# One graph-attention kernel, two tiles' handling moved: three tiles' n by dot products, row tile 0's scores in 768 and 256 columns, its exponent in halves, the GpSimd masks released two minima later

## The edit

The n of tile 5 joins those of 6 and 7 as a dot product on DVE. ACT makes row tile 0's leaky sums of columns 512 to 767 as soon as the n of tile 5 is spread, and those of columns 768 to 1023 after all are. DVE takes row tile 0's minimum in pieces of 768 and 256 columns, and copies `h2T` of tile 7 after both instead of between them. The exponent of row tile 0 runs in two halves with one row sum each, which DVE adds, and PE's transposes of each half wait for that half alone. DVE does `scores(2)` between the two copies of row tile 0's transposed exponent. Each of GpSimd's four masks waits for a minimum two later than before, and its sums of `xs` and `hh` for the last two minima. PE does six `keep_warm` products ahead of the last `attention_rows` and two behind it, where it did three and six. The diff is given without two declarations.

```diff
--- before.py
+++ after.py
@@ -21,11 +21,11 @@
 COUNTED = 2
 EARLY_ROWS = 3
 DVE_COPIED = 2
-DIRECT = 2
+DIRECT = 3
 ROWS_IN = (6, 7, 0, 1, 2, 3, 4, 5)
 ACT_MASKS = {4: 0, 5: 1}
 DVE_MASKS = {4: 2, 5: 3}
-LATE_MASKS = {1: 4, 2: 5, 3: 6, 4: 7}
+LATE_MASKS = {3: 4, 4: 5, 5: 6, 6: 7}
 X_LOADS = [(0, 1), (2, 3), (4, 5, 6, 7)]
 PAIRS = 4
 T1_GROUPS = [(0,), (1,), (2,), (3,), (4, 5), (6, 7)]
@@ -49,6 +49,9 @@
     DIRECT_FROM = T - DIRECT
     DVE_FROM = T - DVE_COPIED
     EARLY = T // 2
+    LATE = T - 2
+    middle = slice(EARLY * P, LATE * P)
+    first_parts = [slice(0, LATE * P), slice(LATE * P, N)]
 
     widths = [len(X_LOADS[0]) * D] + K * [2 * D] + [len(X_LOADS[1]) * D, len(X_LOADS[2]) * D, SMALL, P]
     starts = [P * sum(widths[:n]) for n in range(len(widths))]
@@ -286,8 +291,8 @@
                 make_mask(t)
 
             for t in range(T):
-                if t % 2 == 0:
-                    pool.wait_ge(scores_ready, 5 + t // 2)
+                if t in (0, 2):
+                    pool.wait_ge(scores_ready, T - 1 if t == 0 else T)
                 add_hh(t)
 
         @block.scalar
@@ -352,7 +357,7 @@
 
             def leaky(t, cols=slice(0, N)):
 
-                act.wait_ge(n_spread, EARLY if cols.stop < N else T)
+                act.wait_ge(n_spread, cols.stop // P)
                 if t < DVE_FROM:
                     act.wait_ge(hh_ready, t + 1)
                 else:
@@ -393,14 +398,20 @@
                 if t in ACT_MASKS:
                     make_mask(ACT_MASKS[t])
             hi2(T - 2)
+            leaky(0, middle)
             hh_copy(T - 3)
             leaky(2, halves[0])
-            leaky(0, halves[1])
+            leaky(0, first_parts[1])
             leaky(1, halves[1])
 
             def exponent(t):
                 scores = row[t % ROW_BUFFERS]
                 act.wait_ge(scores_ready, t + 1)
+                if t == 0:
+                    for h, cols in enumerate(halves):
+                        act.activation(scores[:, cols], scores[:, cols], ACT.Exp, bias=neg_max[:, 0:1], scale=-1.0,
+                                       accum_out=den_half[:, h:h + 1]).then_inc(p_ready, 1)
+                    return
                 act.activation(scores, scores, ACT.Exp, bias=neg_max[:, t:t + 1], scale=-1.0,
                                accum_out=den[:, t:t + 1]).then_inc(p_ready, 1)
 
@@ -456,7 +467,10 @@
             def dot_n(t):
 
                 n = t - DIRECT_FROM
-                dve.wait_ge(xn_ready[1], t - COUNTED_FROM + 1)
+                if t < COUNTED_FROM:
+                    dve.wait_ge(xn2_pool, t + 1)
+                else:
+                    dve.wait_ge(xn_ready[1], t - COUNTED_FROM + 1)
                 dve.wait_ge(wa_row_ready, 1)
                 dve.sem_inc(dve_passed)
                 dve.tensor_tensor_reduce(dot_products[:, n, :], xn[:, t, :], wa_row[:], 1.0, 0.0, ALU.mult, ALU.add,
@@ -571,9 +585,12 @@
                 add_neighbours(t)
                 stats2(t)
                 center2(t)
-                if t == T - 1:
-                    scale_n(t - 1)
-                dot_n(t)
+                if t == T - 2:
+                    dot_n(T - 3)
+                    dot_n(T - 2)
+                    scale_n(T - 3)
+            scale_n(T - 2)
+            dot_n(T - 1)
             scale_n(T - 1)
 
             def mask_ready(t):
@@ -590,18 +607,18 @@
                 return dve.tensor_tensor_reduce(buffer, buffer, mask[t][:, cols], -1.0, start, ALU.add, ALU.min, lowest)
 
             def first_scores(half):
-                dve.wait_ge(leaky_ready, EARLY_ROWS * half + 1)
+                dve.wait_ge(leaky_ready, 2 * half + 3)
                 if half == 0:
                     mask_ready(0)
                     dve.sem_inc(dve_passed)
-                    score_rows(0, halves[0], FAR, neg_max_part[:]).then_inc(part_scores, 1)
+                    score_rows(0, first_parts[0], FAR, neg_max_part[:]).then_inc(part_scores, 1)
                 else:
                     dve.wait_ge(part_scores, 1)
                     dve.sem_inc(dve_passed)
-                    score_rows(0, halves[1], neg_max_part[:], neg_max[:, 0:1]).then_inc(scores_ready, 1)
+                    score_rows(0, first_parts[1], neg_max_part[:], neg_max[:, 0:1]).then_inc(scores_ready, 1)
 
             def scores(t):
-                dve.wait_ge(leaky_ready, t + 1 + EARLY_ROWS)
+                dve.wait_ge(leaky_ready, t + 2 + EARLY_ROWS)
                 mask_ready(t)
                 dve.sem_inc(dve_passed)
                 score_rows(t, slice(0, N), FAR, neg_max[:, t:t + 1]).then_inc(scores_ready, 1)
@@ -618,7 +635,10 @@
 
             def result(t):
 
-                dve.wait_ge(p_ready, t + 1)
+                dve.wait_ge(p_ready, t + 2)
+                if t == 0:
+                    dve.tensor_tensor(den[:, 0:1], den_half[:, 0:1], den_half[:, 1:2], ALU.add).then_inc(den_ready, 1)
+                    dve.wait_ge(den_ready, 1)
                 dve.reciprocal(rden[:, t:t + 1], den[:, t:t + 1]).then_inc(rden_ready, 1)
                 dve.wait_ge(rden_ready, t + 1)
                 dve.wait_ge(att_done, t + 1)
@@ -641,14 +661,14 @@
                                   ALU.mult).then_inc(hh_dve, 1)
 
             first_scores(0)
+            first_scores(1)
             hi2_last()
-            first_scores(1)
             scores(1)
             for t in range(DVE_FROM, T):
                 hh_copy(t)
             copy_pT(0, slice(0, T // 2))
+            scores(2)
             copy_pT(0, slice(T // 2, T))
-            scores(2)
             copy_pT(1)
             for t in range(3, T):
                 scores(t)
@@ -792,6 +812,8 @@
                     column = hh[:, t, N_COL:N_COL + 1]
                 if t == EARLY:
                     pe.wait_ge(wa_row_ready, 1)
+                if t == LATE:
+                    pe.wait_ge(leaky_ready, 3)
                 nc.tensor.transpose(n_bc[:, P * t:P * t + P], column.broadcast_to([P, P]), ident[:]).then_inc(n_spread, 1)
 
             def spread_early():
@@ -836,18 +858,18 @@
             transpose2(T - 2)
             attention_rows(T - 3)
             spread_n(T - 4)
+            spread_n(T - 3)
             attention_rows(T - 2)
             transpose2(T - 1)
-            spread_n(T - 3)
-            for t in range(DIRECT_FROM, T):
+            for t in range(LATE, T):
                 spread_n(t)
-            keep_warm(single[0][:], 3)
+            keep_warm(single[0][:], 6)
             attention_rows(T - 1)
 
             def transpose_p(t):
                 for half in range(2):
-                    if half == 0:
-                        pe.wait_ge(p_ready, t + 1)
+                    if t == 0 or half == 0:
+                        pe.wait_ge(p_ready, half + 1 if t == 0 else t + 2)
                     if t >= 2 and half == 0:
                         pe.wait_ge(pT_ready, t)
                         if t - 2 in ACT_HALVES:
@@ -875,7 +897,7 @@
                 if half:
                     ins.then_inc(att_done, 1)
 
-            keep_warm(single[0][:], 6)
+            keep_warm(single[0][:], 2)
             transpose_p(0)
             attend(0, 0)
             transpose_p(1)
```

More of the change, by code:

```diff
@@ L100, in build @@
         den = sb("den", [P, T])
+        den_half = sb("den_half", [P, 2])
         rden = sb("rden", [P, T])
@@ L185, in build @@
         att_done = sem("att_done")
+        den_ready = sem("den_ready")
         rden_ready = sem("rden_ready")
```

## What the kernel has to compute

```python
h = relu(layernorm(x))
x = x + deg * (h @ Wi.T + b) + adj @ (h @ Wj.T)          # deg = row sums of adj
h = relu(layernorm(x))
hh = h @ W                                                # 1024 x 128
e = leaky_relu((hh @ a0)[:, None] + (hh @ a1)[None, :], 0.2)
alpha = softmax(e - 1e9 * (1 - adj), axis=-1)
x = x + concat([alpha @ hh, hh], axis=-1)
```

## The kernel as it stood

| | before |
|---|---|
| median time of 2 runs | 72.85 us (72.78 to 72.91) |
| the profiled execution's own time | 72.92 us |
| its span, slowest core (all cores) | 71.0 us (70.4 to 71.0 us) |
| granted PE clock, all cores | 0.997 to 1.0 |
| PE busy | 66.2 us (93%) |
| DVE busy | 51.2 us (72%) |
| ACT busy | 47.9 us (67%) |
| POOL busy | 32.2 us (45%) |
| chain that ended last, by engine | PE 69%, DMA 10%, DVE 8%, issue 5%, ACT 2% |
| ACT L364, leaky sums, 512 columns at 45.97 us | 0.67 us |
| ACT L364, leaky sums, 1024 columns at 47.68 us | 1.10 us |
| PE L677, six `keep_warm` products at 44.41 us | 1.46 us |

### Profiler output for the unedited kernel

One profiled execution on the slowest core, in us unless ns is written; L12 is line 12 of the kernel. 1 busy time (PEld: TensorE's weight loads), 2 busy tenths in 40 slices (PEclk: granted clock), 3 DMA queues, 4 the chain that ended last, 5 costly groups with the idle time before them and its releaser, 6 DMA issues.

```text
span 71.0 us, 1411 instructions; the slowest of 8 cores (70.4 to 71.0 us)
## 1 busy us (share of the span) xinstructions
PE 66.2 (93%) x464; PEld 56.5 (79%) x464; DVE 51.2 (72%) x138; ACT 47.9 (67%) x85; POOL 32.2 (45%) x56
## 2 busy tenths in 40 slices
PE   3999989999999999999999998889999999999950
PEld 1336657877789999999999985369899999999940
DVE  1057789996534899738998578987999999985310
ACT  3406408599869946799974887797997998663000
POOL 1005005469856089999899440490452243140000
PEclk9999999999999999999999999999999999999999
DMA  0797999999999999999830000000000210401241
GB/s 0 165 273 212 288 342 253 300 316 362 291 364 279 348 309 328 314 344 321 323 155 9 0 0 0 5 0 0 0 0 9 108 39 0 148 0 50 99 120 40
DMA packets 4184, 11.57 MB, mean 163 GB/s; under 512 B 464, under 2 KB 976, under 8 KB 4176
## 3 DMA queue, kind: packets, MB, share of 16 engines
q1 hardware_dynamic: 4032, 11.41, 51.7%
q10 hardware_dynamic: 144, 0.07, 0.5%
HBM read 10.42 MB, written 1.05 MB: 161 GB/s over the span
## 4 chain that ended last, share of the span: by engine, by line
PE 69%; DMA 10%; DVE 8%; issue 5%; SPq 2%; ACT 2%; POOL 1%; DVEq 0%; POOLq 0%
PE single L873 18%; PE single L759 11%; PE single L760 11%; PE pair L671 10%; DMA xs<-in_front 10%; PE pair L666 5%; PE pair L695 3%; PE pair L699 3%; DVE adj_t_raw L590 2%; PE single L666 2%; DVE adj_t_raw L616 2%; PE single L699 2%; PE single L695 1%; DVE stats L427 1%; PE pair L690 1%
## 5 line engine op out<-in xcount | busy, mean ns | idle before, releaser
L759 PE MATMUL single<-mj_hi,adjT 128*128 128x258 f32 (+1 forms) x64 | 16.3, 294 | 0.0
L873 PE MATMUL single<-hh,adj_t_raw 128*128 128x128 f32 x128 | 15.7, 276 | 0.3 <-DVE adj_t_raw L616 0.3
L760 PE MATMUL single<-mj_lo,adjT 128*128 128x256 f32 x64 | 15.6, 281 | 0.0
L873 PEld LDWEIGHTS single<-hh,adj_t_raw 128*128 128x128 f32 x128 | 14.9, 192 | 0.6 <-DVE adj_t_raw L616 0.6
L759 PEld LDWEIGHTS single<-mj_hi,adjT 128*128 128x128 f32 x64 | 12.1, 189 | 0.2
L760 PEld LDWEIGHTS single<-mj_lo,adjT 128*128 128x128 f32 x64 | 12.1, 189 | 0.0
L404 ACT ACTIVATE adj_t_raw<-adj_t_raw,neg_max 128x1024 f32<-128x1024 f32 x8 | 9.2, 1146 | 2.3 <-DVE neg_max L590 2.3
L364 ACT ACTIVATE adj_t_raw<-n_bc,hh 128x512 f32<-128x512 f32 (+1 forms) x11 | 9.4, 877 | 1.6 <-PE n_bc L795 1.6
L590 DVE CUSTOM_DVE_ANT_0 adj_t_raw<-adj_t_raw,mask_raw 128x1024 f32<-128x1024 f32 (+1 forms) x8 | 9.4, 1177 | 0.1
L273 POOL TENSOR_SCALAR xn<-xs,moments 128x256 f32<-128x256 f32 x6 | 8.2, 1367 | 2.5 <-DVE moments L431 2.5
L427 DVE BATCH_NORM_STATS2 stats<-xs 128x6 f32<-128x256 f32 x16 | 6.5, 421 | 3.7 <-DMA xs<-in_front 3.5
(11 more groups left out here) (76 smaller groups left out, 107.5 us busy)
## 6 DMA issues: line engine op xcount, KB each, us to landing
adj_t_raw<-in_adj_t SPq DMA_DIRECT2D x8, 512.0 KB, 13.5
mask_raw<-in_adj SPq DMA_DIRECT2D x8, 512.0 KB, 19.8
out<-xs SPq DMA_DIRECT2D x3, 256.0 KB, 2.3
xs<-in_front SPq DMA_DIRECT2D x2, 256.0 KB, 5.3
wl_raw<-in_front SPq DMA_DIRECT2D x2, 256.0 KB, 5.1
xs<-in_front SPq DMA_DIRECT2D x1, 512.0 KB, 7.7
small<-in_front SPq DMA_DIRECT2D x1, 384.0 KB, 8.2
out<-xs SPq DMA_DIRECT2D x1, 128.0 KB, 2.0
```

The costliest lines, as they stand in the source:

```text
L759: nc.tensor.matmul(bank[:, 0:width], w, mj_hi[:, j, 0:width], start=j == 0, stop=False)
L760: ins = nc.tensor.matmul(bank[:, 0:D], w, mj_lo[:, j, :], start=False, stop=j == T - 1)
L873: ins = nc.tensor.matmul(o_bank[t % O_BANKS][:, 0:H], pT[t % 2][:, j, :], hh[:, j, 0:H], start=j == 0, stop=j == T - 1)
```

## On the chip

Change in run time: -0.83%.

The changed kernel takes 72.48 us (median of 14 runs), the kernel before, timed beside it, 72.98 us (median of 13 runs). The ratio is 0.9917, with a 95% interval from 0.9888 to 0.9945. It is faster, by 0.4 to 0.8 us. The medians hold every run, while the ratios, here and in the table of the experiments, leave out runs in which the chip was in its slower state, and a ratio is not the quotient of the two medians.

What follows compares the result with a forecast made beforehand. PE alone was taken to bound the kernel from 50.58 us, its entry set by DVE and ACT between 42.8 and 49 us. Tile 2's exponent, 0.4 us earlier, moves PE's stretch by 0.4 us: 72.45 us, from 72.1 to 72.9 us.

Steps and rivals of the forecast that it cites:

- The end is set by PE alone, so only its entry counts: PE's last stretch: from 50.58 us on PE runs without a pause; the change can only bring its entry forward, by 0.4 us.
- The gain comes from tile 2's minimum, scores(2), ahead of the second copy of tile 0: DVE: scores(2), no longer behind the 0.6 us second copy, starts near 47.3 us; tile 2's exponent comes 0.4 us earlier.
- Tile 0's minimum comes about 0.3 us earlier: DVE: pieces of 768 (0.96 us) and 256 columns (0.42 us), 0.2 us wait between; neg_max at 44.5 us, about 0.3 us earlier.
- Halving cost ACT: ACT, tile 0's exponent in halves: adds about 0.35 us, so ACT is free as before, near 46.1 us.
- DVE begins tile 1's minimum 0.1 to 0.2 us later, because the copy of h2T stands ahead of it: DVE: the h2T copy (0.42 us) now follows tile 0's minimum, so scores(1) begins 0.1 to 0.2 us later.
- Adding the two row sums costs DVE 0.3 us, but PE keeps its lead: DVE, tile 0's row sums: adding them costs 0.3 us, most of what DVE had won, but not PE's lead.
- The third dot product fits into idle time of DVE, and the last n comes as before: DVE before 40.24 us: dot product and scaling, some 0.5 us, fit into 0.82 us idle; the last n is unmoved.
- The masks come later and still in time: GpSimd's masks: they come later, still ahead of their use; no size given.
- the time might end on the other side: DVE, delayed by h2T and the added wait, falls behind PE once masks run into its minima; exponents late, 73.2 us.
- the forecast's own rule: PE's last stretch: it moves by as much as its entry, tile 2's transposes, comes earlier; forecast 0.4 us.

## Afterwards

### Why the prediction was right in its sum and not in its path

The forecast was 72.45 us, 0.4 us faster; measured were 72.48 us, and 0.43 us in the stage where the change acts. This stage is counted from the start of row tile 0's first minimum on DVE to the start of DVE's last result; in it the kernel before takes 25.90 us and the changed one 25.47.

The main cause of the gain is row tile 0's minimum in pieces of 768 and 256 columns. It is done 0.4 us earlier, so DVE's copy of the transposed tile 0 starts 0.4 us earlier, and with it a chain through PE (tile 0's first products, tile 1's transposes) and DVE up to tile 4's minimum, which sets the end. With the pieces of 512 and 512 put back (in a kernel with the exponent in one piece) the stage took 25.67 us instead of 25.29, 0.38 us more. The gain holds only because GpSimd's masks are kept off DVE's minima of tiles 2 and 3: with the masks alone released as before, tile 2's minimum took 1.83 us instead of 1.22, PE could not enter its last stretch before 7.75 us, and the stage took 25.80 us instead of 25.47.

Two limits stood side by side in the kernel before: PE's entry into its last stretch, tile 2's transposes, at 7.80 us from the first minimum, from which PE needs 18.10 us, and the start of tile 4's minimum at 10.56 us, from which the rest takes 15.34 us. Both give 25.90 us. PE's 18.10 us are 18.05 where it had not stood idle just ahead; with these figures the later of the two limits is the measured end of all six variants, to 0.02 us. The pieces moved both by 0.4 us: with them in, and scores(2) put back behind the second copy, PE entered at 7.41 and tile 4's minimum started at 10.14.

- **The end is set by PE alone, so only its entry counts.** This step failed. It was read from a chain that showed PE without a pause from 50.58 us on. But DVE was as late: tile 4's exponent was ready at 55.83 us and PE took it up at 55.88. In the changed kernel PE entered 0.65 us earlier (7.15 instead of 7.80 us from the first minimum; forecast were 0.4) and gave 0.24 us back, waiting for tile 4's exponent. The end moved by what DVE had won, not by what PE had.
- **The gain comes from tile 2's minimum, scores(2), ahead of the second copy of tile 0.** This step failed. The minimum did come 1.0 us earlier (4.25 instead of 5.25 us from the first minimum), but with that order undone and tile 4's mask made early, away from DVE's minima, the stage took 25.51 us instead of 25.47. The order alone, put into the kernel before, gave 0.05 us. In the changed kernel it matters by a side effect: it sets when GpSimd makes tile 4's mask. With the order undone and the mask left to follow it, the mask fell on tile 3's minimum, which took 1.64 us instead of 1.22, and the stage took 25.89 us, all of the gain lost. Where DVE is faster the order should count for more: with the exponent in one piece PE would enter at 7.41 instead of 7.17 us without it, which by the 18.10 us above makes 25.51 instead of 25.29 us. This is an estimate; no run tried it.
- **Tile 0's minimum comes about 0.3 us earlier.** Right, a little small: 768 columns took 0.96 us as forecast, 256 took 0.48 us (forecast 0.42), and the exponent began 0.4 us earlier. But the forecast gave the step no weight of its own, since the exponent in halves was to use it up on ACT. Halving cost ACT 0.29 us (forecast 0.35).
- **DVE begins tile 1's minimum 0.1 to 0.2 us later, because the copy of h2T stands ahead of it.** Missed: it began 0.06 us earlier, at 1.88 us from the first minimum instead of 1.94. The rows of 0.96 and 0.48 us overlap what follows them by 0.07 us or so, and the copy's 0.42 us held the next minimum up by only 0.34 (44.20 to 44.54). The sum had added full durations. The copy of tile 0 then started at 3.64 us instead of 4.05: 0.35 us of this is a wait for PE's transposes that fell away, since they had their exponent earlier, and the rest is this lead.
- **Adding the two row sums costs DVE 0.3 us, but PE keeps its lead.** The size was 0.17 us, and PE did not keep its lead. With the exponent in one piece and no such sum the stage took 25.29 us, 0.18 less than with the exponent in halves. So the halves, a part of the change, work against it; the timed ratios, 0.9915 and 0.9917, don't part the two kernels.
- **The third dot product fits into idle time of DVE, and the last n comes as before.** As far as the trace shows, right: the idle time of 0.82 us shrank to 0.56, and the first minimum lay between 42.10 and 42.77 us before and between 41.82 and 42.66 us after. No run took this step or the moved `keep_warm` products out alone.
- **The masks come later and still in time.** Right, no minimum waited for one. That their new place is worth 0.33 us was not seen; the forecast had GpSimd's masks only among the ways in which the time might end on the other side.

The forecast also said how the time might end on the other side, at 73.2 us: DVE falls behind PE, tile after tile, once masks run into its minima. DVE did fall behind PE, but once, for 0.24 us, and with no mask on the minima ahead of it.

That 0.4 us came out of both is in part luck. By the forecast's own rule the measured entry would have won 0.65 us. What ended the stage was tile 4's minimum, 0.43 us earlier, for which the forecast's sum had no term.

### What to carry to other kernels

Where one engine ends the chain without a pause, look at how close the next one runs behind it before giving its lead away: a lead beyond that slack is handed back at the first wait. Count a stage from an event that all cores show (here the first minimum), since distances in it agreed to 0.02 us on eight cores, whose spans lay 0.8 us apart in the changed kernel. And when a change moves an engine's work, see what GpSimd starts from the same semaphore, and whether DVE has an instruction with two operands in SBUF just behind it.

### What the runs showed of the hardware

DVE and GpSimd held each other up where a minimum and a mask overlapped. Each DVE minimum of 1024 columns (two inputs in SBUF, 1.21 to 1.22 us undisturbed) that started while GpSimd was making a mask took longer, by nearly the time that the mask still had to run (core 5 of the kernel before, core 6 of the changed one, core 2 of the others):

| kernel, tile | mask still to run | minimum took | longer by |
|---|---|---|---|
| changed, masks released as before, tile 3 | 0.24 us (50.00 - 49.76) | 1.30 us | 0.09 us |
| changed, tile 5 | 0.25 us (55.38 - 55.13) | 1.31 us | 0.09 us |
| before, tile 3 | 0.36 us (50.60 - 50.24) | 1.43 us | 0.21 us |
| only scores(2) put between the two copies of tile 0, tile 2 | 0.42 us (46.84 - 46.42) | 1.49 us | 0.27 us |
| changed, scores(2) put back behind both copies, tile 3 | 0.57 us (50.18 - 49.61) | 1.64 us | 0.42 us |
| changed, masks released as before, tile 2 | 0.76 us (47.55 - 46.79) | 1.83 us | 0.61 us |

The difference between the two is 0.15 us each time (0.16 in the second row). When the minimum came first, it was the mask that took longer: in the run with scores(2) put back and tile 4's mask early, that mask started 0.26 us behind tile 1's minimum and took 1.86 us instead of 1.05, and the minimum kept its 1.21 us. DVE's copies out of PSUM took 0.68 to 0.69 us with or without a mask beside them (the changed kernel's at 48.05 and 49.12 us, beside a mask from 48.65 to 49.70).

The Trainium skill, page SBUF — State Buffer, section Who interferes with whom, says that a DVE instruction with two SBUF inputs contends with a GpSimd instruction that reads SBUF, and that one with at most one SBUF input outside the two-port modes does not. Its section SBUF: two separate sides says that whichever of the two starts first gets the pair of ports for the whole instruction. The rows above agree in all three, the second as far as copies out of PSUM can show it; but the hold-up was 0.15 us less than the full overlap, which the second section's "fully blocks" would give.

A wait of DVE for its own result showed as 0.17 to 0.18 us of idle time (the second piece of tile 0's minimum, the scaling by rden), as in the kernel before.
